# Sums of edge messages taken for two pairs of tiles in a turn of TensorE

### Which function is being tuned?

```python
x_j = x[src]; v_j = x_j[:, :384].reshape(E, 128, 3)
s_j = silu(x_j[:, 384:] @ W1 + b1) @ W3 + b3
rbf = sqrt(2.0 / R_CUT) * sin(n * pi * r / R_CUT) / r          # 20 functions of each edge
edge_basis = rbf * cutoff @ W2 + b2
s1, s2, s3 = split(s_j * edge_basis)
v_msg = v_j * s1[:, :, None] + s3[:, :, None] * edge_attr1[:, None, :]
x = x + segment_sum(concat([v_msg, s2]), dst)                  # first sum over edges
...                                                            # a small network h of each node of the new x
msg = concat([v * s1, dot + s3])                               # depends on the sending node alone
x = x + segment_sum(msg[src], dst)                             # second sum over edges
return layernorm(x_in + x)
```

### Which lines change?

TensorE's loop takes two pairs in a turn. It waits for the first pair's products, makes the basis of the pair two ahead, does the counts that are due at either pair and the next stack turn; then it waits for the second pair's products, makes the next basis, and adds up both pairs, each with its `combine` where one is due. A step of the node network, which stood behind an odd pair, stands behind the two pairs. The last of the 157 pairs is a turn by itself.

```diff
-                for i in range(PAIRS):
-                    pe.wait_ge(L["products_made"], 2 * i + 2)
-                    if i + 2 < PAIRS:
-                        basis(i + 2)
+                def add_pair(i):
+
                     add_up(i)
                     if i >= GP and i == GP * group_of(i) + 1:
                         combine(group_of(i) - 1)
+
+                def count_behind(i):
+
                     if i >= GP and i % GP == 1:
                         count(i // GP - 1, range(0, 2))
                     if i >= GP and i % GP == 2:
                         count(i // GP - 1, range(2, GROUP))
-                    if i % 2 == 0 and i // 2 + 3 < QUADS:
+
+                for i in range(0, PAIRS, 2):
+                    two = i + 1 < PAIRS
+                    pe.wait_ge(L["products_made"], 2 * i + 2)
+                    if i + 2 < PAIRS:
+                        basis(i + 2)
+                    count_behind(i)
+                    if two:
+                        count_behind(i + 1)
+                    if i // 2 + 3 < QUADS:
                         turn_stack(i // 2 + 3, step_at.get(i - 1) if first else None)
-                    if first and i in step_at:
-                        k, w = step_at[i]
+                    if two:
+                        pe.wait_ge(L["products_made"], 2 * i + 4)
+                    if i + 3 < PAIRS:
+                        basis(i + 3)
+                    add_pair(i)
+                    if two:
+                        add_pair(i + 1)
+                    if first and i + 1 in step_at:
+                        k, w = step_at[i + 1]
                         pe.wait_ge(L["stack_taken"], min(i // 2 + 4, QUADS))
                         block_steps[k](w)
```

### What did one profiled run look like?

How to read it: one execution, slowest core, us unless ns; L and a number is a source line. 1 busy time by engine, 2 the same in 40 slices (tenths; PEclk the granted TensorE clock), 3 DMA queues, 4 the chain that set the end, 5 groups by cost and what they waited for, 6 DMA issues and landing times.

```text
span 547.0 us, 14504 instructions
## 1 busy us (share of the span) xinstructions
PE 461.0 (84%) x5181; PEld 290.0 (53%) x5181; DVE 470.6 (86%) x796; ACT 435.1 (80%) x825; POOL 365.9 (67%) x395
## 2 busy tenths in 40 slices
PE   5963977888987997989979999998989898699990
PEld 3411544545644654655645655654655564477770
DVE  4686998999899998999999999999998889663586
ACT  2444886898998998999999999999999899459200
POOL 8846777777777777777777777777777777600100
PEclk9655899999999999999999999999999999799996
DMA  8935888888888888888888888888888887231122
GB/s 236 356 140 176 240 245 252 274 271 250 257 263 269 266 259 285 261 256 263 267 266 280 264 266 270 260 259 272 259 246 279 258 256 239 58 108 38 42 99 93
DMA packets 48065, 125.79 MB, mean 230 GB/s; under 512 B 9539, under 2 KB 22409, under 8 KB 47985
## 3 DMA queue, kind: packets, MB, share of 16 engines
q0 software_dynamic: 25120, 102.91, 61.1%
q1 hardware_dynamic: 18433, 15.76, 9.2%
q10 hardware_dynamic: 4432, 6.10, 3.4%
HBM read 112.73 MB, written 12.00 MB: 228 GB/s over the span
## 4 chain that ended last, share of the span: by engine, by line
POOL 32%; PE 18%; DVE 17%; issue 16%; DMA 10%; ACT 6%; DVEq 1%; ACTq 1%; POOLq 0%
POOL side L602 23%; POOL work L602 9%; DMA side<-node_table,src_c 4%; PE psum L1499 4%; DVE side L1078 3%; PE psum L1393 3%; DMA xw<-in_x 3%; PE psum L1367 2%; PE psum L1355 2%; DMA work<-node_table,src_c 2%; DVE side L1075 2%; ACT side L725 2%; PE psum L1387 2%; ACT scratch L734 1%; DVE side L1226 1%
## 5 line engine op out<-in xcount | busy, mean ns | idle before, releaser
L602 POOL DMA_INDIRECT side<-node_table,src_c x234 | 238.7, 1020 | 71.3 <-issue 65.8
L725 ACT ACTIVATE side<-key_no,less_key 128x320 bf16<-128x320 f32 x314 | 160.6, 567 | 0.3
L734 ACT ACTIVATE scratch<-side,one_f 128x640 bf16<-128x640 bf16 x157 | 129.5, 825 | 0.0
L1387 PE MATMUL psum<-side,scratch 128*32 128x512 f32 x468 | 123.1, 605 | 0.1
L1078 DVE TENSOR_TENSOR side<-side,psum 128x768 f32<-128x768 f32 x117 | 110.9, 948 | 0.0
L1355 PE MATMUL psum<-w2s,scratch 128*128 128x384 bf16 x314 | 79.1, 335 | 34.9 <-DVE side L1078 26.7
L602 POOL DMA_INDIRECT work<-node_table,src_c x80 | 82.3, 1029 | 34.2 <-issue 33.0
L1393 PE MATMUL psum<-side,scratch 128*32 128x128 f32 x1404 | 98.4, 275 | 0.0
L1075 DVE TENSOR_TENSOR side<-side,psum 128x512 f32<-128x512 f32 x117 | 79.9, 683 | 19.2 <-DMA side<-node_table,src_c 18.7
L1393 PEld LDWEIGHTS psum<-side,scratch 128*32 128x32 f32 x1404 | 71.1, 109 | 0.0
L1367 PE MATMUL psum<-scratch 128*128 128x320 bf16 x314 | 65.3, 318 | 0.9 <-ACT scratch L734 0.9
(11 more groups left out here) (226 smaller groups left out, 785.1 us busy)
## 6 DMA issues: line engine op xcount, KB each, us to landing
side<-node_table,src_c POOLq DMA_INDIRECT x234
sum_rows<-stage SPq DMA_DIRECT2D x208, 16.0 KB
sum_rows<-zeros_bf SPq DMA_DIRECT2D x1, 2688.0 KB, 19.8
node_table<-work ACTq DMA_DIRECT2D x8, 320.0 KB, 3.6
scratch<-sum_rows SPq DMA_DIRECT2D x10, 256.0 KB, 4.7
work<-sum_rows SPq DMA_DIRECT2D x10, 256.0 KB, 3.4
out<-xw SPq DMA_DIRECT2D x9, 256.0 KB
xw<-in_x ACTq DMA_DIRECT2D x1, 1728.0 KB
```

The source lines that it names most:

```text
L602: g.indirect_dma_start(out=rows[i % SLOT_PAIRS][:, j, :], out_offset=None, in_=node_table, in_offset=bass.IndirectOffsetOnAxis(ap=src_c[:, ...
L725: a.activation(key_off[:, b, j, :], key_no[:, :], ACT.Abs, bias=less_key[:, t:t + 1]).then_inc(L["key_off_made"], 1)
L734: a.activation(key_hot[:, n % 2, t:t + 2, :], key_off[:, b, :, :], ACT.Relu, bias=one_f[:, :], scale=-1.0).then_inc(L["key_hot_made"], 1)
L1387: mm(bank[b][j * SPAN:(j + 1) * SPAN, :], hot[:, n % 2, t + j, 0, :], rows[s][:, j, 0:4 * C], start=first, stop=True, skip_group_check=True)
```

### What were the times without the change?

| | before |
|---|---|
| median of 3 runs | 548.78 us (545.14 to 551.16) |
| the profiled execution | 548.86 us, span 547.0 us |
| TensorE (PE) busy | 461.0 us, 84% |
| VectorE (DVE) busy | 470.6 us, 86% |
| ScalarE (ACT) busy | 435.1 us, 80% |
| GpSimd (POOL) busy | 365.9 us, 67% |
| chain that ended last | POOL 32%, PE 18%, DVE 17%, issue 16%, DMA 10%, ACT 6% |

### What happened to the run time?

Run time went up by 2.2%.

| | before | after |
|---|---|---|
| median | 546.46 us (10 runs, 543.83 to 551.16) | 559.91 us (10 runs, 555.25 to 562.0) |
| profiled execution, span | 548.86 us, 547.0 us | 557.51 us, 555.7 us |
| PE, DVE, ACT, POOL busy | 461.0, 470.6, 435.1, 365.9 us | 446.7, 471.3, 435.5, 361.7 us |
| chain that ended last | POOL 32%, PE 18%, ACT 6% | PE 34%, ACT 24%, POOL 3% |

The ratio, that of the means of the runs, is 1.0222, with a 95% interval from 1.0177 to 1.0267. That is 12 us on 546.5; the two medians lie 13.5 us apart.

What follows compares the result with a forecast made beforehand. The prediction took GpSimd's 314 gathers to fill the loop; 24 us of bank 7 waits less 12 saved went mostly into TensorE's idle time, and 548.8 + 4 us for the gates made 553 us, range 544 to 565.

Steps and rivals of the forecast that it cites:

- bank 7: Before the stack turn, TensorE waits where ScalarE empties the bank late: 48 block steps at 0.5 us, 24 us.
- the gates: They reach VectorE one pair's sums, about 1 us, later: 8 blocks at 0.5 us, 4 us.
- GpSimd sets the pace of the kernel before: In the pair loop, 44 to 461 us, 314 gathers of 0.95 us fill GpSimd from end to end.
- the saving of paired sums: On TensorE, sums back to back save 0.15 us per two pairs, at most 12 us, off the path.
- TensorE's idle 25.9 us: TensorE's loop waits for VectorE, said to supply most of the 12 us left from 24 less 12 saved.

### Why was the prediction right, and where it was wrong?

**What was forecast.** 553 us, 4 us more than before, in a range from 544 to 565; the likeliest outcome was a change within 1%, with 0.45, ahead of slower by over 1%, with 0.41. Measured were 559.9 us, 12 us more. The side was right and the time lies in a range of 21 us, but the loss is three times the forecast one. The forecast named the place of the loss, bank 7, and put its cost at nothing; its 4 us came from another term, the gates. That the range held is in part luck.

**The outcome and its main cause.** The change made the kernel 12 us slower (ratio 1.0222). The main cause is where it puts the stack turn: ahead of the wait for the second pair's products, of the second basis and of all sums. The turn waits for ScalarE to empty bank 7 (27 us in front of it, 8.4 before), and as TensorE's matmuls ran in program order, all that stands behind it waits too. With that turn alone moved behind the second basis, and everything else of the change kept, the loss shrank from 2.2% to 0.44% (551.6 us against 549.0). The place alone isn't enough: the same early turn in the kernel before, whose sums are neither paired nor behind the counts, cost 0.33%. It takes a second thing that holds the sums back as well, and either of two will do. Early turn with paired sums, and the second pair's counts put behind them, cost 2.25%; early turn with early counts (ahead of all sums), and the first pair added up at once behind them, cost 2.56%. Early counts without the early turn, but behind the even pair's sums, cost nothing (0.9993). Why the second matters only beside the early turn is taken up below.

**Right: GpSimd sets the pace of the kernel before.** The forecast read this from gathers that fill the loop with 0.34 us between them. Spare copies of 26.2 us in all on GpSimd made the kernel 19 us longer, and 22.1 us on ScalarE or 15.9 us on VectorE did nothing measurable. TensorE, of which the forecast says that it isn't what sets the pace, wasn't tried so. The Trainium skill, Perfetto Trace Analysis, section "Identifying the Most-Contended Engine", takes the engine with the highest occupancy for the one to work on. Here that would be VectorE with 86% busy, and GpSimd is the last with 67%: the measurement says otherwise, because the idle time between gathers isn't counted as busy and isn't free either.

**Right: bank 7 is the tight place, and roughly how much waiting it brings.** Forecast were 48 steps of the node network at 0.5 us, 24 us of waiting in front of the stack turn. It rose by 18.6 us, 0.39 us for a step.

**Right, and worth nothing: the saving of paired sums.** Four passes of two pairs' sums take 1.91 us back to back (341.04 to 342.95 in the kernel after), where two separate ones take 2 x 1.05 us. TensorE's busy time fell by 14 us (12 were forecast); with the first pair's sums put ahead again it was 466.0 us, not 446.7. It bought no time, as the forecast said of work off the path.

**Wrong, and the step that failed: that TensorE's idle 25.9 us would take in most of the waiting for bank 7.** Idle time takes in a new wait only where the two fall together, and these don't: of the 27.0 us in front of the stack turn, 25.8 us passed when the second pair's products were already made and TensorE could have gone on (4.9 of 8.4 us in the kernel before). The new waits came ahead of work that others needed: VectorE waited 11.2 us for a basis (none before), ScalarE 22.9 us for sums (3.3 before).

**Wrong in size: the gates at VectorE.** The gates are the last step of the node network for a block of nodes, and VectorE needs them. The forecast gave 8 blocks at 0.5 us, 4 us, for the only term of its sum. VectorE's wait for them rose from 1.1 to 12.8 us, 1.5 us a block. The step stands behind both pairs' sums and TensorE's new waits; that this is the reason is argued. It isn't the cause by itself: with the stack turn moved this wait was 14.6 us and most of the loss was gone, and with the first pair's sums put ahead it was 3.3 us at a loss of 2.56%.

**Missed: the count waits too.** The forecast has no word on the counts. Drawn ahead of the second pair's products, the count waits for VectorE to add the last one, 23.1 us in 13 waits, up to 2.9 us. Here the idle time did take in most: VectorE adds the last count right behind those same products, so that only 6.3 us, 0.5 us at a time, lie behind them. With the counts early in the kernel before, 15.6 us of such waits cost nothing.

**Why one hold is cheap and two are dear.** A hold is here what makes sums or basis come later. The engines behind GpSimd have slack: the 22.1 us put on ScalarE vanished. The early turn alone fits in it. With a second hold, the chain of waits of the changed kernel runs through TensorE (34%), ScalarE (24%) and VectorE (18%), with GpSimd at 3%: these three wait for one another and fall behind the gathers, whose last one came only 2 us later while ScalarE ended 9.4 us later. That the shift from one to the other is a matter of used-up slack is argued from these numbers, not tried by itself.

**The clock isn't the reason.** The granted clock of TensorE was 1.00 from 60 to 468 us before and 0.97 after (2.4 GHz is full, 1.2 GHz the lower level). It falls in short stretches behind waits: TensorE stood 2.22 us until 103.83 us, and from 106 to 108 us the clock was 0.50. With the turn moved it was 0.97 too, at a fifth of the loss, and with early counts alone 0.98, at none. The Trainium skill, TensorE: Matmul & The Clock Gate, section "HAM oscillation — how this bites in real kernels", describes such a fall behind waits; in these runs it is seen, and it isn't what decides.

### What carries over to other kernels?

In a loop where every engine works in program order, ask of each instruction that you draw forward what it waits for, and what then stands behind it. Work that waits for a shared bank belongs behind the work that other engines wait for, but not right ahead of the next user of that bank: with the stack turn behind both pairs' sums and right ahead of the step that uses bank 7 too, the kernel was 5.3% slower than before. Idle time of the engine takes in a new wait only while it would have been idle anyway: here that held for 16.8 of the 23.1 us in front of the counts, and for 1.2 of the 27.0 us in front of the stack turns. Which engine paces such a loop is found by adding a small useless operation to one engine at a time; busy shares of 86% (VectorE), 80% (ScalarE) and 67% (GpSimd) put the one that paced it last.

### What did the runs show of the hardware?

- GpSimd issued an indirect gather of 128 rows in 0.95 us (median) and started the next 0.30 us behind its end at the earliest. At 1.25 us each, 314 of them need 392 us of the 417 us loop, though the page of the profile shows GpSimd only 67% busy.
- A copy of 128x256 floats took 0.418 us on ScalarE, 0.412 us on GpSimd and 0.286 us on VectorE (medians); the longest on GpSimd took 1.22 us.
- Float matmuls that write different quarters of the PSUM partitions ran side by side: a pass over a pair's products holds two matmuls of 128x512 and several of 128x128. The two of 128x512 both start at 341.04 us in the kernel after, each shown as 0.62 us long, and the next passes start 0.43 to 0.45 us apart (341.49, 341.92 and 342.35 us). The ends are modelled; the starts are what shows it.
